# Row maxima of the attention scores over 512 keys per matmul, 32 matmuls per head group in place of 40 over 384

**Profile.** One profiled execution on the slowest core, in us unless ns is written; L12 is line 12 of the kernel. 1 busy time (PEld: TensorE's weight loads), 2 busy tenths in 40 slices (PEclk: granted clock), 3 DMA queues, 4 the chain that ended last, 5 costly groups with the idle time before them and its releaser, 6 DMA issues. The chain is left out here.

```text
span 1393.8 us, 16382 instructions
## 1 busy us (share of the span) xinstructions
PE 1309.1 (94%) x6080; PEld 1062.7 (76%) x6080; DVE 905.7 (65%) x1505; ACT 703.3 (50%) x883; POOL 221.0 (16%) x150
## 2 busy tenths in 40 slices
PE   7999999999999999999999999999999998985765
PEld 5889877777997777789877777997777766864554
DVE  6237778764778778467778774777788667672221
ACT  4334565667436665754455667345656763222211
POOL 5130000101200010111001101200001014514332
PEclk9999999999999999999999999999999998976977
DMA  7620003024400022143002002301000278544675
GB/s 222 229 102 20 12 1 97 17 70 142 162 1 12 24 74 85 34 166 104 12 1 89 12 13 80 99 1 57 12 23 24 57 260 246 185 139 100 138 145 84
DMA packets 70303, 116.78 MB, mean 84 GB/s; under 512 B 9776, under 2 KB 32304, under 8 KB 70224
## 3 DMA queue, kind: packets, MB, share of 16 engines
q1 hardware_dynamic: 56992, 77.05, 17.6%
q0 software_dynamic: 11056, 34.49, 9.2%
q10 hardware_dynamic: 2176, 4.19, 0.9%
HBM read 88.38 MB, written 48.49 MB: 98 GB/s over the span
## 5 line engine op out<-in xcount | busy, mean ns | idle before, releaser
L785 DVE TENSOR_TENSOR work<-banks,work 128x1024 fp32r<-128x1024 f32 (+3 forms) x248 | 294.1, 1186 | 152.4 <-ACT banks L719 150.2
L718 ACT ACTIVATE work<-banks 128x1024 fp32r<-128x1024 f32 (+3 forms) x248 | 247.4, 998 | 275.7 <-PE banks L906 275.7
L765 DVE TENSOR_REDUCE a_m_part<-banks 128x1 f32<-128x384 f32 (+1 forms) x640 | 329.3, 539 | 69.8 <-PE banks L880 59.2
L914 PE MATMUL banks<-work,values_hi 128*97 128x512 f32 (+1 forms) x960 | 301.9, 395 | 0.0
L719 ACT ACTIVATE banks<-banks 128x1024 f32<-128x1024 f32 (+3 forms) x248 | 245.9, 991 | 0.0
L880 PE MATMUL banks<-a_kt_hi,a_q_hi 96*128 96x384 f32 (+1 forms) x640 | 202.1, 344 | 4.5 <-DVE a_m_part L765 4.3
L904 PE MATMUL banks<-a_q_hi,a_kt_hi 97*128 97x512 f32 (+1 forms) x480 | 190.5, 397 | 2.6 <-DVE work L785 2.6
L905 PE MATMUL banks<-a_q_lo,a_kt_hi 96*128 96x512 f32 (+1 forms) x480 | 190.3, 396 | 0.0
L906 PE MATMUL banks<-a_q_hi,a_kt_lo 96*128 96x512 f32 (+1 forms) x480 | 189.1, 394 | 0.0
L914 PE MATMUL banks<-work,values_lo 128*97 128x512 f32 (+1 forms) x480 | 189.1, 394 | 0.0
L914 PEld LDWEIGHTS banks<-work,values_hi 128*97 128x97 f32 (+1 forms) x960 | 154.4, 163 | 40.0 <-ACT group_result L728 2.3
(11 more groups left out here) (184 smaller groups left out, 1566.5 us busy)
## 6 DMA issues: line engine op xcount, KB each, us to landing
slot_rows<-empty_slots SPq DMA_DIRECT2D x8, 2112.0 KB, 12.0
landing<-context_t POOLq DMA_DIRECT2D x14, 768.0 KB, 7.9
queries_t<-queries_leaving SPq DMA_DIRECT2D x24, 256.0 KB, 2.5
queries_landing<-queries_t POOLq DMA_DIRECT2D x16, 384.0 KB, 3.7
sums_spread<-softmax_sums SPq DMA_DIRECT2D x16, 384.0 KB, 3.1
attended_t<-group_result SPq DMA_DIRECT2D x16, 384.0 KB, 3.5
values_lo<-attended_t SPq DMA_DIRECT2D x8, 768.0 KB, 6.7
e_xg<-slot_rows SPq DMA_DIRECT2D x23, 264.0 KB, 3.4
```

The lines of the kernel that those rows point to most:

```text
L718: nc.scalar.activation(p_at(0, g)[0:m, cols], s_in[:, cols], ACT.Exp, scale=SCALE)
L765: nc.vector.reduce_max(m_part[:, j, c:c + 1], m_ps[:, n % 2, 0:CHUNKS[c][1]], AX_X).then_inc(mm_reduced, 1)
L785: nc.vector.tensor_tensor(p_at(1, g)[0:m, cols], full[:, cols], p_at(0, g)[0:m, cols], ALU.subtract).then_inc(p_split if whole else p_half ...
L914: last = nc.tensor.matmul(o_ps[0:R, half, :], stationary, moving, start=(t == 0 and n == 0), stop=(t == NTL - 1 and n == 2))
```

**Timings so far.**

| what | value |
|---|---|
| measured time, median of 3 runs | 1398.59 us (1396.68 to 1400.67) |
| profiled execution, its own time | 1395.58 us |
| its span | 1393.8 us |
| TensorE matmul busy | 1309.1 us, 94% |
| VectorE busy | 905.7 us, 65% |
| ScalarE busy | 703.3 us, 50% |
| GpSimd busy | 221.0 us, 16% |

**Reference program.**

```python
# x (4, 256, 512), ctx_4096 (4, 1601, 512); 16 heads in 4 key/value groups of 4, head size 96
def xattn(latents, context, Wq, Wk, Wv, Wo):
    hidden = jnp.concatenate([context, latents], axis=1)          # 1601 + 256 = 1857 keys
    q = (latents @ Wq.T).reshape(b, q_len, H, HD)
    k = (hidden @ Wk.T).reshape(b, s_len, KV, HD)
    v = (hidden @ Wv.T).reshape(b, s_len, KV, HD)
    ...
    scores = jnp.einsum('bkgqd,bksd->bkgqs', q, k) * scale
    attn = jax.nn.softmax(scores, axis=-1)
    out = jnp.einsum('bkgqs,bksd->bkgqd', attn, v)
    ...
    return out @ Wo.T

def ffn(x, W_gate, b_gate, W_e, b_e):                             # 8 experts, top 2
    logits = x @ W_gate + b_gate
    _, top_idx = jax.lax.top_k(logits, TOP_K)
    y_all = jax.nn.relu(jnp.einsum('bsd,edh->bseh', x, W_e) + b_e)
    y = jnp.take_along_axis(y_all, top_idx[..., None], axis=2)
    return y.mean(axis=2)

x = x + xattn(_layernorm(x), ctx_4096, Wq, Wk, Wv, Wo)
x = x + ffn(_layernorm(x), W_gate, b_gate, W_e, b_e)
```

**Change tried.** The chunks of keys of the maxima get widths of their own: 512, 512, 512 and 321 in place of four of 384 and one of 321. With 8 blocks of 128 query rows that makes 32 jobs per head group, not 40. They are spread over the same ten key tiles, as 3, 3, 3, 3, 4, 3, 3, 3, 3, 4. In the projections the first chunk carries no jobs, since a job then needs keys of the second one.

```diff
--- before.py
+++ after.py
@@ -358,9 +358,11 @@
     PC = BLOCKS + CW // P
     NPR = PC * NCH
     LAST_KEYS = PC * (NCH - 1) - 1
-    NJB = NJ * NCH
-    JOBS_AT, JOBS_PER = 3, 4
-    M_AT = JOBS_AT + NJB // JOBS_PER
+    JOB_CHUNKS = [(s0, min(BANK, S - s0)) for s0 in range(0, S, BANK)]
+    NJC = len(JOB_CHUNKS)
+    NJB = NJ * NJC
+    JOBS_AT, JOB_TILES = 3, 10
+    M_AT = JOBS_AT + JOB_TILES
     INVERT_AT = 5
 
     CREDIT = 3
@@ -405,7 +407,7 @@
         q_hi = sb("a_q_hi", [R, 2, GQ], F32R)
         q_lo = sb("a_q_lo", [HD, 2, GQ], F32R)
         table = sb("a_table", [1, 1])
-        m_part = sb("a_m_part", [P, NJ, NCH])
+        m_part = sb("a_m_part", [P, NJ, NJC])
         m_all = sb("a_m_all", [P, NJ])
         m_row = sb("a_m_row", [NJ, P], F32R)
         s_ps = banks[:, 0:2 * HV, :].rearrange("p (s a) n -> p s a n", s=2)
@@ -479,8 +481,8 @@
             kv, t = divmod(g, NTL)
             if kv + 1 >= KV or not JOBS_AT <= t < M_AT:
                 return []
-            n0 = (t - JOBS_AT) * JOBS_PER
-            return [(kv + 1, n) for n in range(n0, n0 + JOBS_PER)]
+            first, end = [NJB * n // JOB_TILES for n in (t - JOBS_AT, t - JOBS_AT + 1)]
+            return [(kv + 1, n) for n in range(first, end)]
 
         def projections():
 
@@ -492,12 +494,17 @@
 
 
             items.insert(LAST_KEYS, items.pop(LAST_KEYS + 1))
-            counts = [0, 0, 2, 2, 2, 2] * (NCH - 1) + [2, 3, 3, 0, 0, 0]
+            counts = [0] * PC + [0, 0, 2, 2, 2, 2] * (NCH - 2) + [2, 3, 3, 0, 0, 0]
             assert len(counts) == NPR and sum(counts) == NJB
             n = 0
             for index, ((what, c, i), count) in enumerate(zip(items, counts)):
                 yield what, index, c, i, list(range(n, n + count))
                 n += count
+
+        def keys_before(c):
+
+            chunk = (sum(JOB_CHUNKS[c]) - 1) // CW
+            return chunk * PC if chunk < NCH - 1 else LAST_KEYS
 
         def key_pieces(m):
 
@@ -762,7 +769,7 @@
             def reduce_job(b, kv, n):
                 c, j = divmod(n, NJ)
                 dve.wait_ge(mm_done, b * KV * NJB + kv * NJB + n + 1)
-                nc.vector.reduce_max(m_part[:, j, c:c + 1], m_ps[:, n % 2, 0:CHUNKS[c][1]], AX_X).then_inc(mm_reduced, 1)
+                nc.vector.reduce_max(m_part[:, j, c:c + 1], m_ps[:, n % 2, 0:JOB_CHUNKS[c][1]], AX_X).then_inc(mm_reduced, 1)
 
             def join_m(b, kv):
 
@@ -873,7 +880,7 @@
             def job(b, kv, n):
 
                 c, j = divmod(n, NJ)
-                s0, w = CHUNKS[c]
+                s0, w = JOB_CHUNKS[c]
                 w = even(w)
                 if kv > 0 or n >= 2:
                     pe.wait_ge(mm_reduced, CREDIT + b * KV * NJB + kv * NJB + n - 1)
@@ -888,7 +895,7 @@
                     pe.wait_ge(q_hi_done, b * KV + 1)
 
                     c = n // NJ
-                    pe.wait_ge(pr_split, projected(b, c * PC if c < NCH - 1 else LAST_KEYS) + 1)
+                    pe.wait_ge(pr_split, projected(b, keys_before(c)) + 1)
                 job(b, 0, n)
 
             def turn_m(b, kv):
@@ -999,9 +1006,8 @@
                             pe.wait_ge(p_split, (b + 1) * NG)
                         if t == M_AT and kv + 1 < KV:
                             turn_m(b, kv + 1)
-                        if jobs:
-                            job(b, *jobs[2])
-                            job(b, *jobs[3])
+                        for later in jobs[2:]:
+                            job(b, *later)
                         values(g - 2, 1).then_inc(pv_done, 1)
 
             project(0)
```

**After the run.** New time over old: 0.9971, so close to no change.

The kernel after takes 1392.55 us (median of 20 runs, 1384.72 to 1399.16), the kernel before 1395.87 us (20 runs beside them, 1393.27 to 1401.52). The ratio is 0.9971 with a 95% interval of 0.9958 to 0.9984: about 4 us faster, between 2.2 and 5.9 us by the interval.

A forecast was written before the change was run, and what follows sets the result against it. TensorE was taken to bound the kernel where the change acts. Savings of 2.9 us in key tiles, about 0.1 us in each of 4 projection groups and 1.5 us of waits made 4.8 off 1398.6: 1394 us, range 1389 to 1398.5.

The forecast's parts named there:

- The likelier case: Whole kernel: faster by over 0.3%, chance 0.5, against 0.44 for within 0.3%.
- a fixed cost per matmul: TensorE: fewer matmuls save their cost beyond columns, 2.9 us in key tiles, about 0.1 us per group in projections.
- the wait for VectorE: Weight loads in key tiles: 1.5 us of waits on reductions saved, mostly in a group's first job tile.
- A reduction of 512: VectorE, row maxima: one should take about 0.68 us, the sum per group falling by about 1.2 us.
- The way to the other side: Key tiles: reductions 0.13 us longer hold TensorE once in each job tile, adding 15.6 us, making 1414; chance 0.06.

**Why the prediction was right in its time and wrong in its shares.**

The kernel was predicted at 1394 us, 4.8 us under the 1398.6 us that three runs of the kernel before had given, range 1389 to 1398.5. It measured 1392.55 us beside 1395.87 us before (20 runs of each), ratio 0.9971, about 4 us less; the forecast as a ratio was 0.9966. The likelier case, faster by over 0.3%, was missed by a hair. The gain lies in the attention: 755.86 us before, 751.95 us after, over four batches. Two terms made up the 4.8 us, 3.3 for the matmuls and 1.5 for waits; the runs give about 1 and 2.7. One was too large and the other too small by nearly the same amount, so that the sum came out near is in part luck.

**The main cause** is that TensorE waits less for VectorE's reductions. Two banks hold the results of the row-maximum matmuls, and each such matmul needs the reduction of the one two back. With four to a key tile, the last two stood directly behind one another, and the pair cost 0.39 us for 0.35 us of columns in such a tile; VectorE's load also delayed the first tiles of a group. Of the 0.94 us that the attention of a batch got shorter, 0.68 go when the reductions of both kernels are made light. With 40 matmuls of 384 keys kept and only the fourth of a tile moved by one matmul, the kernel gained as much as by the change (ratio 0.9973, interval 0.9957 to 0.9989; in the attention 1.50 us a batch), and the tile fell from 3.54 to 3.51 us. With the 32 wide matmuls kept but packed four to a tile, it was slower than before (ratio 1.0041, interval 1.0025 to 1.0058).

**The step that failed: a fixed cost per matmul.** The prediction took 0.183 us for a matmul of 384 from the difference of two key tiles, where three quarters of 0.234 us would be 0.175, and it read the rest as overhead that goes with the matmul: 3.3 us in all, 2.9 in the key tiles and 0.4 in the projections. That rest was mostly the pair's wait: time that was there to be gained, but not by having fewer matmuls. From start to start the row-maximum matmuls in the attention of a batch took 22.3 us before and 21.3 after; at the 0.175, 0.234 and 0.147 us that matmuls of 384, 512 and 321 columns take without a wait, 120 of them come to 20.3 us and 96 to 20.4, so these rows show no fixed cost. With reductions over half the columns in both kernels, 40 against 32 matmuls differ by 0.26 us per batch, about 1 us over four, and that is the most that these runs leave for a fixed cost; waits of 0.09 and 0.06 us in the first job tiles of the second and third head group, with 40 matmuls, are still in it. In the projections nothing was gained that can be seen (73.96 and 74.30 us before, 74.00 and 74.07 after).

"TensorE: Matmul & The Clock Gate" of the Trainium skill, section "Back-to-back issue gap", gives N/2.4 + 2.5 ns for the gap of an isolated matmul of N columns at the warm clock. An estimate from it: eight gaps fewer with the same columns save 0.02 us per group, 0.3 us over 16 groups. The trace agrees that a gap is nearly all columns, 0.175 us at 384 and 0.234 at 512 at a granted clock of 1.00, but both are some 8% longer than the formula's 0.163 and 0.216.

**The mis-sized term: the wait for VectorE.** The prediction put at 1.5 us the wait for reductions that the change would take away, mostly in the first job tile of a group. Whole against half reductions, it is 188.85 - 186.93 = 1.92 us per batch before and 187.91 - 186.67 = 1.24 after, so 0.68 less, 2.7 us over four batches. Where it would show was half right: the two tiles after the copying of a result fall from 6.93 to 6.7 us, and the plain job tiles from 3.54 to 3.49. What was misread is how much of the wait is hidden: the weight loads of the kernel before wait 23.9 us for reductions, the prediction took nearly all of it as hidden behind running matmuls, and light reductions make the four batches about 7.7 us shorter.

**What held.** A reduction of 512 was worked out at 0.68 us from 550 ns for 384 and 488 ns for 321; its mean is 684 ns. "VectorE: DVE Perf Modes" of the Trainium skill, section "The TRN2 errata — SBUF-src ops pay a fixed extra latency per instruction", gives 120 cycles plus one per element at 0.96 GHz from PSUM, an estimate of 658 ns: the slope agrees with the trace, 684 - 551 = 133 ns for the 128 columns from 384 to 512, and the fixed part here is 26 ns longer.

**The way to the other side**, wide reductions that hold TensorE in all ten job tiles and make 1414 us, was real, but small. In this kernel it happens in the one tile with four wide matmuls, whose pair takes 0.59 us for 0.47 us of columns, and by about as much in the last job tile, with four matmuls of 321 keys. With the wide matmuls packed four to a tile it happens in six, and the attention of a batch takes 190.31 us where it took 188.85 before.

**What to carry to other kernels.**

When the cost of an instruction is read as the difference of two tiles, look at the distance between starts inside the tile before calling the rest a fixed cost: here one pair held it. When two engines pass small buffers to and fro, what counts is the distance between an instruction and the one that frees its buffer. Moving one matmul by one place was worth at least as much here as merging 40 of them into 32, and the merge without the thinner spacing was worth less than nothing. Both together, wide matmuls with no two side by side, were not run.

**What the runs showed of the hardware.**

Reductions that follow one another without a wait overlap: two of 512 columns took 1.29 us from the first start to the last end, 0.60 us from start to start, where one lasts 0.69. From the end of a reduction to the start of the weight load of the matmul that waited for it 0.05 us pass (451.69 to 451.74 us before, 440.36 to 440.41 after). A weight load that started 0.12 us after the matmul in front of it had started cost 0.04 us, one that started 0.25 us after it cost 0.12. The whole time of one kernel spreads over 14 us (1384.72 to 1399.16). In the six traces, one for each kernel, the last stage, the same in all, took 255 to 265 us, while the attention of a batch repeats within 0.1 us in the first three batches of each.
